# Attention by head: the product of probabilities and values in one fp32 pass instead of split parts

## What was changed

`weigh` becomes one fp32 product a head: PT itself is the stationary operand, V with its ones column in fp32 (`vx`, 9 columns) the moving one. Ph, Pl, the three parts of V and all that makes them are gone, and so is the sum over parts. PT has two halves, one for each of two sequences. VectorE normalises straight from PSUM, one sequence later than before; in cross-attention GpSimd still multiplies by the query mask and adds. In TensorE's order the four `score` of a block now stand together ahead of its four `weigh`. `vx` is one tile for both attentions.

```diff
-            def weigh(gp, r, j, k):
-                h = HB * j + k
-                values = vp[:, gp, r, h, :, :].rearrange("p a d -> p (a d)")
-                nc.tensor.matmul(outs[r % 2][:, h, :], Ph[:, j, k, :], values, start=True, stop=False,
-                                 skip_group_check=True)
-                return nc.tensor.matmul(outs[r % 2][:, h, :], Pl[:, j, k, :], values, start=False, stop=True,
-                                        skip_group_check=True)
+            def weigh(gp, r, j):
+                for k in range(HB):
+                    h = HB * j + k
+                    ins = nc.tensor.matmul(psO[r % 2][:, h, 0:DH + 1], PT[:, r % 2, j, k, :],
+                                           vx[:, gp, r, h, 0:DH + 1], start=True, stop=True, skip_group_check=True)
+                ins.then_inc(weighed.sem, 1)
...
+                        for k in range(HB):
+                            ins = score(sgp, sr, sj, k)
+                        ins.then_inc(scored.sem, 1)
+                    if j == 1 and left >= 2:
+                        turn_max(b + 2, r)
...
-                        pe.wait_ge(summed.sem, summed.at(b - 1))
-                    pe.wait_ge(lo_made.sem, lo_made.at(NBLK * b + j + 1))
-                    for k in range(HB):
-                        if j == 1 and k == HB // 2 and left >= 2:
-                            turn_max(b + 2, r)
-                        if more:
-                            ins = score(sgp, sr, sj, k)
-                        done = weigh(gp, r, j, k)
-                    if more:
-                        ins.then_inc(scored.sem, 1)
-                    done.then_inc(weighed.sem, 1)
+                        pe.wait_ge(normed.sem, normed.at(b))
+                    if own:
+                        pe.wait_ge(selected.sem, selected.at(NBLK * b + j + 1))
+                    else:
+                        pe.wait_ge(exp_done.sem, exp_done.at(NBLK * b + j + 1))
+                    weigh(gp, r, j)
...
-                nc.scalar.activation(Ph[:, j, :, :], PT[:, j, :, :], ACT.Copy,
-                                     scale=P_SCALE).then_inc(hi_made.sem, 1)
...
-                nc.vector.scalar_tensor_tensor(out=Pl[:, j, :, :], in0=PT[:, j, :, :], scalar=P_SCALE,
-                                               in1=Ph[:, j, :, :], op0=ALU.mult,
-                                               op1=ALU.subtract).then_inc(lo_made.sem, 1)
...
-                nc.vector.tensor_reduce(osum[:, :, :], outs[r % 2].rearrange("p h (a d) -> p h d a", a=VP), AX.X,
-                                        ALU.add).then_inc(summed.sem, 1)
-                dve.wait_ge(summed.sem, summed.at(b + 1))
-                nc.vector.reciprocal(rden[:, 0, :], osum[:, :, DH]).then_inc(inverted.sem, 1)
+                nc.vector.reciprocal(rden[:, :], psO[(r + 1) % 2][:, :, DH]).then_inc(inverted.sem, 1)
...
+                nc.vector.tensor_tensor(O[:, :, :], psO[(r + 1) % 2][:, :, 0:DH],
+                                        rden[:, :].unsqueeze(2).to_broadcast([128, H, DH]),
+                                        ALU.mult).then_inc(normed.sem, 1)
```

More of the change, by code:

```diff
@@ L131, in head_attention @@
     KT = KS + 2
-    VP = 3
     SCALE = C ** -0.5 if own else DH ** -0.5
@@ L182, in head_attention @@
         Qs, Ks = stack
-        vf = sb("vf", [128, GT], F32)
-        vp = sb("vp", [128, 2, G, H, VP, DH + 1], BF16)
+        vx = consts["vx"]
         mx = sb("mx", [128, 2, H], F32)
         negm = sb("negm", [H, 2, 2, 128], BF16)
[L187 to L190, removed]
+        PT = sb("PT", [128, 2, NBLK, HB, 128], F32)
+        rden = sb("rden", [128, H], F32)
         O = sb("O", [128, H, DH], F32)
@@ L195, in head_attention @@
         psT = [ps(f"psT{n}", [128, HB, 128]) for n in range(2)]
-        psO = [ps(f"psO{n}", [128, 512]) for n in range(2)]
+        psO = [ps(f"psO{n}", [128, H, 32]) for n in range(2)]
         psH = ps("psH", [128, 512])
         psM = ps("psM", [128, 512])
-        outs = [t[:, 0:H * VP * (DH + 1)].rearrange("p (h a) -> p h a", h=H) for t in psO]
         s_w = sem("weights")
@@ L215, in head_attention @@
         v_done = signal("v_projected")
-        v_taken = signal("v_taken")
-        v_split = signal("v_split")
-        v_rest = signal("v_rest")
         v_ready = signal("v_ready")
@@ L235, in head_attention @@
         selected = signal("selected")
-        weighed = signal("weighed", 4)
+        weighed = signal("weighed", 8)
+        inverted = signal("inverted")
         normed = signal("normed", 1)
-        out_turned = signal("out_turned")
+        query_masked = signal("query_masked")
+        out_turned = signal("out_turned", 1)
         out_copied = signal("out_copied")
@@ L241, in head_attention @@
         added = signal("added", 1)
[L242 to L245, removed]
+        negated = signal("negated")
         own_pool = signal("own_pool")
@@ L249, in head_attention @@
         NW = 5
+        NONES = 4 if own else 2
         NSTACK = (len(Q_PARTS) + len(K_RUNS)) * 16
@@ L306, in _ @@
                 sp.dma_start(X[:, 2 * G:B, :], xt[:, 2 * G:B, :]).then_inc(s_x[1], 16)
-            sp.wait_ge(s_ones, 4 if own else 3)
+            sp.wait_ge(s_ones, NONES)
             for n in range(2):
@@ L399, in prep_transpose @@
                 pe.wait_ge(ln_done.sem, ln_done.at(g + 1))
-                pe.wait_ge(v_taken.sem, v_taken.at(g))
+                pe.wait_ge(v_ready.sem, v_ready.at(g))
                 for r in range(G):
@@ L473, in _ @@
             pe.wait_ge(s_rows, 16 * (2 if own else 12))
-            pe.wait_ge(s_ones, 4 if own else 3)
+            pe.wait_ge(s_ones, NONES)
             pe.wait_ge(stacked[0].sem, stacked[0].at(NSTACK))
@@ L491, in _ @@
                 ins.then_inc(scored_t.sem, 1)
-            for s in (weighed,) + ((out_projected,) if own else ()):
+            for s in (weighed,) + ((out_turned, out_projected) if own else ()):
                 s.credit(nc.tensor)
@@ L521, in step @@
                     if own and j == 2:
-                        pe.wait_ge(normed.sem, normed.at(b))
+                        pe.wait_ge(normed.sem, normed.at(b + 1))
                         if left >= 2:
@@ L568, in _ @@
             if own:
-                pe.wait_ge(normed.sem, normed.at(B))
+                pe.wait_ge(normed.sem, normed.at(B + 1))
                 turn_out(B)
@@ L577, in copy_hT, with copy_v @@
                 nc.scalar.activation(hT[:, :], psH[:, :], ACT.Copy).then_inc(hT_ready.sem, 1)
-            def copy_v(g):
+            def copy_v(g, gp):
                 act.wait_ge(v_done.sem, v_done.at(g + 1))
[L581 to L592, removed]
+                act.wait_ge(weighed.sem, weighed.at(NBLK * G * (g - 1)))
+                nc.scalar.activation(vx[:, gp, :, :, 0:DH], psH[:, :].rearrange("p (b h d) -> p b h d", b=G, h=H),
+                                     ACT.Copy).then_inc(v_ready.sem, 1)
             def high_qk(n, g, gp, nth_before):
@@ L603, in mid_qk @@
                 nc.scalar.activation(parts[n][:, 1, :], full[n][:, :], ACT.Copy).then_inc(mid_ready.sem, 1)
-            act.wait_ge(s_ones, 4 if own else 3)
+            act.wait_ge(s_ones, NONES)
             for g in range(2):
@@ L612, in _, with exponentials @@
                 if own and g == 0:
[L613 to L617, removed]
+                    copy_v(0, 0)
+            def exponentials(n, half_, j):
                 act.wait_ge(scored_t.sem, scored_t.at(n + 1))
-                act.wait_ge(lo_made.sem, lo_made.at(n - NBLK + 1))
-                nc.scalar.activation(PT[:, j, :, :], psT[j % 2][:, :, :], ACT.Exp,
+                act.wait_ge(weighed.sem, weighed.at(n - 2 * NBLK + 1))
+                nc.scalar.activation(PT[:, half_, j, :, :], psT[j % 2][:, :, :], ACT.Exp,
                                      scale=SCALE).then_inc(exp_done.sem, 1)
[L624 to L630, removed]
-                nc.scalar.activation(Ph[:, j, :, :], PT[:, j, :, :], ACT.Copy,
-                                     scale=P_SCALE).then_inc(hi_made.sem, 1)
             def copy_out(b):
@@ L639, in _ @@
             for j in range(3):
-                exponentials(j, j)
-            for j in range(2):
-                high(j, j)
+                exponentials(j, 0, j)
             def step(g, gp, r, left):
@@ L647, in step @@
                     if j < 1 or left >= 1:
-                        exponentials(NBLK * b + j + 3, (j + 3) % NBLK)
+                        exponentials(NBLK * b + j + 3, r % 2 if j < 1 else (r + 1) % 2, (j + 3) % NBLK)
                     if own and j == 2:
                         copy_out(b)
-                    if j < 2 or left >= 1:
-                        high(NBLK * b + j + 2, (j + 2) % NBLK)
                     if own and r == 0 and j == 1 and left >= G:
[L654 to L658, removed]
+                        copy_v(g + 1, 1 - gp)
                     if left >= 2 * G - r:
@@ L697, in root, with select @@
```

(93 more changed lines are left out.)

## The program it belongs to

```python
scores = jnp.einsum('bhqd,bhkd->bhqk', q, k) * scale      # 128 x 128 a head
attn = jax.nn.softmax(masked(scores), axis=-1)
out = jnp.einsum('bhqk,bhkd->bhqd', attn, v)              # 128 x 8 a head
```

## The kernel as it stood

| | us |
|---|---|
| median of 3 runs (range) | 1393.21 (1392.92 to 1397.49) |
| span of the profiled execution | 1388.1 |
| PE busy / PEld (weight loads) | 1041.1 / 672.4 |
| DVE (VectorE) / ACT (ScalarE) / POOL (GpSimd) busy | 724.0 / 496.0 / 384.7 |

### Profiler output for the unedited kernel

The page is one execution under the profiler, slowest core; times in us unless marked ns, Lnnn a source line. Parts: engine busy times, 40 slices in busy tenths (PEclk is TensorE's granted clock), DMA queues, the critical chain, the costliest instruction groups (busy, mean ns, idle before and its releaser), DMA issues. The chain is left out here.

```text
span 1388.1 us, 22825 instructions
## 1 busy us (share of the span) xinstructions
PE 1041.1 (75%) x6726; PEld 672.4 (48%) x6767; DVE 724.0 (52%) x1887; ACT 496.0 (36%) x987; POOL 384.7 (28%) x502
## 2 busy tenths in 40 slices
PE   3499879898897933697688679674769977664796
PEld 1245445454454511464454345443657755553695
DVE  2256546464554641575575566566931152565674
ACT  2144434344343411354354345451124424242211
POOL 2234333343232312133242232121100132211562
PEclk9999999996555555555555555555579976798898
DMA  4424042140431014431441342200122110013112
GB/s 115 71 34 69 2 69 44 25 69 4 65 50 21 1 35 72 70 58 26 71 65 41 47 73 43 32 4 10 38 71 63 55 42 2 22 38 100 33 52 70
DMA packets 47427, 64.95 MB, mean 47 GB/s; under 512 B 11048, under 2 KB 39112, under 8 KB 45704
## 3 DMA queue, kind: packets, MB, share of 16 engines
q1 hardware_dynamic: 47368, 64.24, 24.6%
HBM read 46.19 MB, written 17.30 MB: 46 GB/s over the span
## 5 line engine op out<-in xcount | busy, mean ns | idle before, releaser
L621 ACT ACTIVATE a_PT<-a_psT 128x512 f32<-128x512 f32 x128 | 76.4, 598 | 267.5 <-PE a_psT L439 267.5
L432 PE MATMUL c_psS<-c_ks,c_qs 49*128 49x128 bf16 x512 | 142.8, 293 | 23.0 <-DMA c_ks<-spill_dram 19.6
L830 DVE TENSOR_REDUCE a_mx<-a_psS 128x4 f32<-128x512 f32 x128 | 88.4, 691 | 134.1 <-PE a_psS L432 133.7
L432 PE MATMUL a_psS<-a_ks,a_qs 48*128 48x128 bf16 x512 | 139.9, 286 | 18.2 <-DVE a_Pl L847 6.1
L621 ACT ACTIVATE c_PT<-c_psT 128x512 f32<-128x512 f32 x128 | 76.3, 597 | 213.4 <-PE c_psT L439 212.8
L703 POOL TENSOR_SCALAR_AFFINE_SELECT a_PT<-a_PT 128x512 f32<-128x512 f32 x128 | 81.7, 639 | 227.9 <-ACT a_PT L621 227.7
L439 PE MATMUL c_psT<-c_qs,c_ks 51*128 51x128 bf16 x512 | 77.2, 305 | 69.5 <-DMA c_qs<-c_negm 69.2
L830 DVE TENSOR_REDUCE c_mx<-c_psS 128x4 f32<-128x512 f32 x128 | 87.1, 683 | 58.9 <-PE c_psS L432 57.0
L447 PE MATMUL c_psO<-c_vp,c_Ph 128*128 128x27 bf16 x512 | 99.7, 203 | 2.5 <-DVE c_Pl L847 2.2
L447 PE MATMUL a_psO<-a_vp,a_Ph 128*128 128x27 bf16 x512 | 99.7, 203 | 1.1 <-DVE a_Pl L847 1.1
L439 PE MATMUL a_psT<-a_qs,a_ks 50*128 50x128 bf16 x512 | 77.1, 304 | 30.4 <-DMA a_qs<-a_negm 30.0
(11 more groups left out here) (260 smaller groups left out, 2075.7 us busy)
## 6 DMA issues: line engine op xcount, KB each, us to landing
a_qs<-spill_dram SPq DMA_DIRECT2D x48, 128.0 KB
c_qs<-spill_dram SPq DMA_DIRECT2D x48, 128.0 KB
rb_w<-w_dram SPq DMA_DIRECT2D x16, 256.0 KB, 3.0
e_w<-ew_dram SPq DMA_DIRECT2D x16, 256.0 KB, 3.0
a_ks<-spill_dram SPq DMA_DIRECT2D x8, 384.0 KB
c_ks<-spill_dram SPq DMA_DIRECT2D x8, 384.0 KB
dwt_dram<-ra_dwt SPq DMA_DIRECT2D x8, 320.0 KB, 2.7
rc_dwt<-dwt_dram SPq DMA_DIRECT2D x8, 320.0 KB, 3.2
```

The lines of the kernel that those rows point to most:

```text
L432: return nc.tensor.matmul(psS[j % 2][:, k, :], Qs[0:KS, gp, h, r * T:(r + 1) * T], Ks[0:KS, gp, h, r * T:(r + 1) * T], start=not own, stop ...
L621: nc.scalar.activation(PT[:, j, :, :], psT[j % 2][:, :, :], ACT.Exp, scale=SCALE).then_inc(exp_done.sem, 1)
L830: nc.vector.tensor_reduce(mx[:, r % 2, HB * j:HB * j + HB], psS[j % 2][:, :, :], AX.X, ALU.max).then_inc(maxed.sem, 1)
```

## On the chip

Change in run time: +8.5%.

The changed kernel takes 1510.62 us (median of 4 runs, 1505.87 to 1514.24) against 1393.07 us (1389.27 to 1397.49): a ratio of 1.0848, 95% interval 1.0808 to 1.0887, 117.6 us slower.

What follows compares the result with a forecast made beforehand. TensorE was taken to set the pace in both attentions: 1393 us plus 164 us for costlier heads minus 58 us of hidden or removed waits gave 1499 us, lowered to 1490 us for denser packing; range 1400 to 1540 us.

Steps and rivals of the forecast that it cites:

- TensorE sets the pace, and the work taken from the others is worth nothing: Both attentions: TensorE busy 373.5 of 427 and 288.4 of 368 us; VectorE and ScalarE work removed lies off the path.
- The fp32 product costs 0.45 us: Product with V, per head: one fp32 product with 9 columns costs 0.45 us, from the nearest row, four in 1.88 us.
- The clock doesn't rise to make it 0.24 us: Attentions: slower pace assumed for the fp32 products, since fp32 projections keep about 1133 ns at granted clocks 1.0 and 0.5.
- The rival, the faster pace: Fp32 products in the attentions run at 0.24 us each, head 0.34 us, kernel about 1342 us; faster outcome given 14%.
- A head costs 0.16 us more, 164 us for 1024: TensorE in both attentions: a head goes from 0.39 to 0.55 us, adding 164 us over 1024 heads.
- the 0.39 us of a head before: TensorE before the change: time from one score to the next, taken as one score and two narrow products.
- 0.55 us for a head after: TensorE after the change: 0.10 us for a score standing together with others, plus a 0.45 us fp32 product.
- Waits hide 58 us of the rise: Attentions: DMA waits hide 46 us, about 3.3 us for each of 14; short waits of about 12 us go too.
- The last 9 us, taken off the sum of 1499 us for denser packing: TensorE: denser packing may give a little back, so 1490 us was predicted in place of 1499 us.

## Looking back

### Why the prediction was nearly right, and where its terms were not

The forecast was 1490 us; the changed kernel takes 1510.62 us, 117.6 us slower than before. The main cause of the measured outcome is the fp32 product: its stationary operand, 128 columns of probabilities, takes 0.45 us to bring in and use, where the pair of 16-bit products that it replaces takes 0.05 us. Put alone into the kernel before it cost 250 us (1640.36 us), and within the new order of the work 200 us (1510.62 against 1310.65 us). TensorE's busy time in the two attentions rose by about the same in both cases, 361 and 353 us; what the kernel's time doesn't show of it went into TensorE's idle time. With 64 of the 128 columns the product took 0.24 us and the kernel 1387.25 us; with bf16 operands the kernel took 1270.37 us.

**TensorE sets the pace, and the work taken from the others is worth nothing: right.** VectorE and ScalarE have 183 and 164 us less to do. The kernel with all of the change but the order (1635.68 us) and the one with the fp32 product alone (1640.36 us) have ratios whose intervals overlap (1.1755 and 1.1797).

**The fp32 product costs 0.45 us, read from the router's products of the same form at the slower pace: right.** It takes 0.45 us (1.81 us for four).

**The clock doesn't rise to make it 0.24 us: right here.** The product's 2048 load records in the two attentions have a median of 333 ns and a least of 286 ns, durations that stretches of half clock (1.2 GHz) show. The rival, the faster pace, is real all the same: with the scores spread over all 128 partitions the same products ran at 0.25 us a head, score and all, in stretches with a granted clock of 1.00. The prediction chose the slower pace because the fp32 projections inside the attentions kept about 1133 ns at granted clocks of 1.0 and 0.5 alike; after the change they still do.

**A head costs 0.16 us more, 164 us for 1024: the term that was mis-sized.** The step was that the four scores, standing together, cost 0.10 us each in front of the fp32 products. They cost 0.14 us, 0.56 us for the four: some 0.16 us, as one turn would take, stands between the last of them and the first product. With 16-bit products behind them four scores take the same 0.56 us. The block grew from 1.97 to 2.76 us, 0.20 us a head and 202 us in all.

**The gain from the new order stands in the sum without a name.** The prediction took the 0.39 us of a head before for the time of one score and two narrow products. The products themselves are 0.15 us of it; some 0.24 us were two turns, from scores on 48 to 51 partitions to products on 128 and back. Its 0.55 us for a head after came from rows where like products stand in fours, without turns. So the 0.16 us between them hold a loss from the fp32 product and a gain from fewer turns, and the prediction names only the first. Neither is small: the new order alone takes 80 us off the kernel before (1310.65 us) and 125 us off the fp32 kernel (1635.68 to 1510.62 us). Taken one after the other, the change is a gain of 80 us from the order and then a loss of 200 us from the product. The forecast came near because both paces were read from a trace and not added up from parts; that they were read in two different orders, and that this fitted the change, was luck.

**Waits hide 58 us of the rise: right in kind, too small.** The waits for the DMA of the row maxima fell from 99.2 to 35.6 us, 64 us where 46 had been put, and TensorE's idle time in the two attentions fell by 79.4 us in all. With 202 and 79 in place of 164 and 58 the sum is 1393 + 202 - 79 = 1516 us; measured were 1511 us. The two errors, 38 us too little work and 21 us too little hidden, partly made up for each other. The last 9 us, taken off the sum of 1499 us for denser packing, went the wrong way.

### What to carry to other kernels

Where a stationary operand is used for few moving columns, count the bringing in of its columns, not the products: one fp32 product with 128 stationary columns took as long as eight pairs of 16-bit products with 27 moving columns. And look at the partitions of neighbouring products: products that alternate between 48 and 128 partitions cost some 0.1 us a turn here, and putting them in groups of four, with no other change, took 80 us of 1390 off. A change that brings two such things should be run in halves before either is judged.

### What the runs showed of the hardware

- A record's duration hides the pace. The narrow 16-bit products have records of 0.19 us and starts 0.03 us apart in a group.
- A turn between products on 48 to 51 and on 128 partitions costs whatever the type of the probabilities: three pairs of turns fewer take 0.68 us off a block of four heads in the 16-bit kernel (1.97 to 1.29 us) and 0.62 us in the fp32 kernel (3.38 to 2.76 us). With 128 partitions on both sides a score hides beneath the loads of the fp32 product (0.46 us for both, against 0.45 us for the product).
- The granted clock in the records can mislead. It reads 1.00 through both attentions of the changed kernel and 0.50 through the cross-attention of the kernel before, yet the fp32 projections in them take 1134 ns each in both. In the changed kernel the line stays at full until the attentions are over:

```profile
PEclk9999999999999999999999999999957998889798
```

  A duration of a known product (an fp32 load of 128 columns: 333 ns at the slower pace, about 190 ns at the faster) tells the pace where that line doesn't.
- Scores over 128 partitions, most of them zero, brought stretches of full pace into both attentions: in self-attention half of the product's load records are at 192 ns or less. In all the other runs together the attentions have two short ones, about 10 us (from 144 us on) in the kernel before with the new order and about 3 us (at 322 us) in the kernel before. Why that form raises the clock was not settled: the probabilities in it were all close to 1 as well.
